# Leaky relu of two attention hops split between ScalarE and GpSimd, two inversions and two copies moved, new orders

## The edit

VectorE's `slope` is gone. The leaky relu e = p + q is now written as 0.2 (p + q) + relu(0.8 (p + q)). ScalarE makes the second part (`steep_part`, one relu per chunk with a column as bias), GpSimd adds the mask's bias to the slanted row (`add_hidden_bias`, both chunks at once), and VectorE's `hide_edges` adds the two and takes the top. One of the two terms, times 0.2, is the same over a whole softmax and is left out (before, it was left out in another form). `keep_residual` goes from ScalarE to GpSimd, `second_input` from ScalarE to VectorE, and the addition of epsilon for norms 1 and 2 from VectorE to GpSimd. Norms 3 and 4 get their inverse root from ScalarE as exp(-0.5 ln(v + eps)) instead of from GpSimd's power; for the last graph's norm 4 that was so before. All PSUM bank tables and the order of the calls on TensorE, VectorE, ScalarE and GpSimd are new.

```diff
+                def add_hidden_bias(b, h):
+
+                    if h == 0:
+                        pool.wait_ge(biased, b + 1)
+                    pool.wait_ge(slanted_ready[h], b + 1)
+                    nc.gpsimd.tensor_tensor(edge[b], slanted[b][:].broadcast_to([128, NC, N]), hidden_bias[:, b], ALU.add).then_inc(veiled[h], 1)
+
                 def invert_std(b, n):
 
+                    pool.wait_ge(averaged[n], b + 1)
+                    nc.gpsimd.tensor_scalar(var_eps[b][:], moments[b][:, :, 1], EPS, None, ALU.add).then_inc(var_ready[n], 1)
                     pool.wait_ge(var_ready[n], b + 1)
                     nc.gpsimd.tensor_tensor(inv_std[b][:], var_eps[b][:], mhalf[:], ALU.pow).then_inc(inv_done[n], 1)
 
-                add_ones_rows(0); value_weights(); spread_value_biases(); code(0); hide(0); code(1); code(2); code(3)
-                add_ones_rows(1); add_ones_rows(2); add_ones_rows(3); hide(1); hide(2); hide(3); invert_std(0, 0)
-                invert_std(1, 0); invert_std(0, 1); invert_std(2, 0); invert_std(1, 1); invert_std(3, 0)
-                invert_std(2, 1); invert_std(3, 1); invert_std(0, 2); invert_std(1, 2); invert_std(0, 3)
-                invert_std(2, 2); invert_std(3, 2); invert_std(1, 3); invert_std(2, 3)
+                def keep_residual(b, f):
+
+                    pool.wait_ge(turned[2 * f], b + 1)
+                    nc.gpsimd.tensor_scalar(ff_res[b], ff_in[b][:], cols[:, COL_ADD + f:COL_ADD + f + 1], None,
+                                            ALU.add).then_inc(res_ready[f], 1)
+
+                value_weights(); add_ones_rows(0); add_ones_rows(1); add_ones_rows(2); add_ones_rows(3)
+                spread_value_biases(); code(0); hide(0); code(1); hide(1); code(2); hide(2); code(3); hide(3)
+                invert_std(0, 0); keep_residual(0, 0); invert_std(0, 1); invert_std(1, 0); add_hidden_bias(0, 0)
+                keep_residual(1, 0); invert_std(2, 0); invert_std(3, 0); keep_residual(2, 0); add_hidden_bias(0, 1)
+                invert_std(1, 1); keep_residual(3, 0); invert_std(2, 1); add_hidden_bias(1, 0); invert_std(3, 1)
+                add_hidden_bias(2, 0); keep_residual(0, 1); add_hidden_bias(1, 1); add_hidden_bias(3, 0)
+                add_hidden_bias(2, 1); add_hidden_bias(3, 1); keep_residual(1, 1); keep_residual(2, 1)
+                keep_residual(3, 1)
...
-                def keep_residual(b, f):
-
-                    act.wait_ge(turned[2 * f], b + 1)
-                    nc.scalar.activation(ff_res[b], ff_in[b][:], ACT.Identity,
-                                         bias=cols[:, COL_ADD + f:COL_ADD + f + 1]).then_inc(res_ready[f], 1)
+                def invert_std(b, n):
+
+                    if b == 0:
+                        act.wait_ge(eps_ready, 1)
+                    act.wait_ge(averaged[n], b + 1)
+                    nc.scalar.activation(log_var[b][:], moments[b][:, :, 1], ACT.Ln, bias=eps_col[:, 0:1]).then_inc(
+                        log_done[n], 1)
+                    act.wait_ge(log_done[n], b + 1)
+                    nc.scalar.activation(inv_std[b][:], log_var[b][:], ACT.Exp, scale=-0.5).then_inc(inv_done[n], 1)
 
                 def invert_last_std():
 
@@ -367,16 +389,25 @@
                                                     (ACT.Gelu, ACT.Relu)[f], bias=cols[:, COL_B1 + FC * f + k:COL_B1 + FC * f + k + 1])
                     last.then_inc(hid_act[f], 1)
 
-                def keep_column(b, h):
+                def keep_columns(b, h):
 
                     act.wait_ge(wh_mm[h], b + 1)
-                    nc.scalar.copy(p_col[:, b, h, :], bank[WH_BANK[h][b]][:, :].rearrange("p (c i) -> p c i", c=NC)[:, :, D + 1]
-                                   ).then_inc(p_ready[h], 1)
+                    nc.scalar.copy(edge_cols[:, b, h], bank[WH_BANK[h][b]][:, :].rearrange("p (c i) -> p c i", c=NC)[:, :, D:GW]
+                                   ).then_inc(cols_ready[h], 1)
 
                 def slant(b, h):
 
                     act.wait_ge(front_mm[h], b + 1)
-                    nc.scalar.mul(slanted[b], bank[FRONT_BANK[h][b]][:, 0:N], SLOPE).then_inc(slanted_ready[h], 1)
+                    nc.scalar.mul(slanted[b][:, 0, :], bank[FRONT_BANK[h][b]][:, 0:N], SLOPE).then_inc(slanted_ready[h], 1)
+
+                def steep_part(b, h):
+
+                    act.wait_ge(cols_ready[h], b + 1)
+                    act.wait_ge(front_mm[h], b + 1)
+                    for c in range(NC):
+                        nc.scalar.activation(steep[b][:, c, :], bank[FRONT_BANK[h][b]][:, 0:N], ACT.Relu,
+                                             bias=edge_cols[:, b, h, c, 1:2], scale=1.0 - SLOPE).then_inc(
+                                                 steep_ready[h], 1)
 
                 def hop_exps(b, h):
 
@@ -386,33 +417,27 @@
                                                     bias=neg_top[b][:, c:c + 1], accum_out=weight_sum[b][:, c:c + 1])
                     last.then_inc(exped[h], 1)
 
-                def second_input(b):
-
-                    act.wait_ge(hop0_mm, b + 1)
-                    nc.scalar.copy(hop_second[b][:], bank[BACK_BANK[b]][:, 0:N]).then_inc(second_in, 1)
...
-                    pe.wait_ge(p_ready[h], b + 1)
+                    pe.wait_ge(cols_ready[h], b + 1)
                     for c in range(NC):
                         last = nc.tensor.transpose(bank[FRONT_BANK[h][b]][:, 128 * c:128 * c + 128],
-                                                   p_col[:, b, h, c:c + 1].to_broadcast([128, 128]), ident[:])
+                                                   edge_cols[:, b, h, c, 0:1].to_broadcast([128, 128]), ident[:])
                     last.then_inc(front_mm[h], 1)
 
...
-                def add_eps(b, n):
-
-                    dve.wait_ge(averaged[n], b + 1)
-                    nc.vector.tensor_scalar(var_eps[b][:], moments[b][:, :, 1], EPS, None, ALU.add).then_inc(var_ready[n], 1)
-
...
-                def slope(b, h):
-
-                    dve.wait_ge(wh_mm[h], b + 1)
-                    dve.wait_ge(slanted_ready[h], b + 1)
-                    for c in range(NC):
-                        mine = bank[WH_BANK[h][b]][:, N * c + D:N * c + D + 1]
-                        nc.vector.scalar_tensor_tensor(out=leaky[b][:, c, :], in0=slanted[b], scalar=mine,
-                                                       in1=bank[FRONT_BANK[h][b]][:, 0:N], op0=ALU.add,
-                                                       op1=ALU.max).then_inc(leaky_done[h], 1)
-
                 def hide_edges(b, h):
 
-                    if h == 0:
-                        dve.wait_ge(biased, b + 1)
-                    for c in range(NC):
-                        dve.wait_ge(leaky_done[h], NC * b + c + 1)
-                        last = nc.vector.tensor_tensor_reduce(edge[b][:, c, :], leaky[b][:, c, :], hidden_bias[:, b, c, :],
+                    dve.wait_ge(veiled[h], b + 1)
+                    for c in range(NC):
+                        dve.wait_ge(steep_ready[h], NC * b + c + 1)
+                        last = nc.vector.tensor_tensor_reduce(edge[b][:, c, :], steep[b][:, c, :], edge[b][:, c, :],
                                                               -1.0, 3.0e38, ALU.add, ALU.min, neg_top[b][:, c:c + 1])
                     last.then_inc(shifted[h], 1)
+
+                def second_input(b):
+
+                    dve.wait_ge(hop0_mm, b + 1)
+                    nc.vector.tensor_copy(hop_second[b][:], bank[BACK_BANK[b]][:, 0:N]).then_inc(second_in, 1)
...
```

More of the change, by code:

```diff
@@ L63 @@
           ("bv", (R, D), F32), ("w_v", (D, R * D), F32), ("rows", (NROWS, D), F32), ("w_late", (D, W_END), F32)]
-Q_BANK = (0, 4, 2, 3)
+Q_BANK = (0, 0, 2, 4)
 K_FIRST_BANK = 1
[L67 to L82, removed]
+V_BANK = (6, 7, 6, 2)
+FLAG_BANK, PREP_BANK, BIAS_BANK = 5, 3, 4
+TURN_MAX_BANK = (5, 6, 6, 7)
+S_BANK = (((0, 2, 3, 4), (1, 5, 6, 7)), ((5, 0, 1, 3), (1, 0, 4, 2)),
+          ((6, 0, 1, 4), (1, 0, 6, 3)), ((0, 1, 4, 2), (2, 4, 1, 7)))
+T_BANK = (((5, 1, 7, 3), (7, 4, 1, 5)), ((2, 6, 3, 0), (3, 6, 2, 5)),
+          ((1, 4, 2, 0), (2, 7, 4, 5)), ((4, 7, 2, 1), (5, 3, 4, 6)))
+MIX_BANK = (7, 5, 0, 1)
+SUM_BANK = ((7, 3, 0, 1), (6, 5, 0, 5), (0, 1, 6, 3), (6, 7, 4, 3))
+TURN_BANK = ((7, 5, 0, 1), (5, 5, 2, 1), (1, 3, 6, 3))
+HID_BANK = (((3, 0), (5, 3), (3, 0), (1, 3)),
+            ((6, 4), (7, 1), (6, 1), (3, 1)))
+WH_BANK = ((2, 3, 2, 0), (2, 3, 5, 4))
+FRONT_BANK = ((3, 1, 5, 5), (0, 1, 7, 1))
+BACK_BANK = (2, 6, 7, 3)
+LAST_BANK = 7
 def build(nc, a, out):
@@ L136, in build @@
         stats, moments = each("stats", [128, NC, 6]), each("moments", [128, NC, 2])
-        var_eps, inv_std = each("var_eps", [128, NC]), each("inv_std", [128, NC])
+        var_eps, log_var, inv_std = each("var_eps", [128, NC]), each("log_var", [128, NC]), each("inv_std", [128, NC])
         ff_in, hop_first, hop_second = (each(n, [128, N]) for n in ("ff_in", "hop_first", "hop_second"))
@@ L141, in build @@
```

(125 more changed lines are left out.)

143 lines of the change are left out of this document (42 added, 101 removed).

## The computation

```python
# layer 0: 8 heads of 16, one value matrix for each relation r = adj
attn = softmax((x @ Wq + bq) @ (x @ Wk + bk)^T / 4)
out = sum over r of (attn * (adj == r)) @ (x @ Wv[r] + bv[r])
x = LN(x + out @ Wo + bo)                  # norm 1
x = LN(x + gelu(x @ W1 + b1) @ W2 + b2)    # norm 2
# layer 1: two hops of graph attention
def gat(h, adj, W, a):
    Wh = h @ W
    e = Wh @ a[:128] + (Wh @ a[128:])^T
    e = leaky_relu(e, 0.2)
    return softmax(where(adj > 0, e, -9e15), axis=1) @ Wh
h = gat(gat(x, adj, W1, a1), adj, W2, a2)
h = LN(x + h)                              # norm 3
h = LN(h + relu(h @ w_ff1 + b_ff1) @ w_ff2 + b_ff2)   # norm 4
```

## Baseline

| what | before |
|---|---|
| time, median of 3 | 115.92 us (115.58 to 116.11) |
| profiled execution | 115.32 us, its span 113.5 us on the slowest core |
| spans of the 8 cores | 111.8 to 113.5 us |
| ScalarE busy | 76.6 us (67%) |
| TensorE's busy tenths | `6999999999799999999999999995989999999800` |
| VectorE's | `5549996999999799989975994697997899676440` |
| ScalarE's | `4127996847476596195899897799669697475410` |
| GpSimd's | `3050499999500950002250022202020220230200` |
| chain that ended last | TensorE 57%, VectorE 15%, ScalarE 11%, DMA 6%, issue 4% |
| VectorE in 24 to 36 us | busy 12.00 of 12.00 us |

### Its profile

One profiled execution on the slowest core, in us unless ns is written; L12 is line 12 of the kernel. 1 busy time (PEld: TensorE's weight loads), 2 busy tenths in 40 slices (PEclk: granted clock), 3 DMA queues, 4 the chain that ended last, 5 costly groups with the idle time before them and its releaser, 6 DMA issues.

```text
span 113.5 us, 2583 instructions; the slowest of 8 cores (111.8 to 113.5 us)
## 1 busy us (share of the span) xinstructions
PE 102.5 (90%) x976; PEld 78.2 (69%) x976; DVE 92.1 (81%) x262; ACT 76.6 (67%) x178; POOL 33.8 (30%) x43
## 2 busy tenths in 40 slices
PE   6999999999799999999999999995989999999800
PEld 6877577665375444697566989983858969989700
DVE  5549996999999799989975994697997899676440
ACT  4127996847476596195899897799669697475410
POOL 3050499999950500002250022202020220230200
PEclk9999999999999999999999999999999999999996
DMA  3999963000000000000000000000000000101020
GB/s 95 197 142 406 326 117 138 0 6 0 0 3 6 3 0 6 0 0 0 6 0 0 6 0 0 0 0 0 3 0 6 0 3 0 46 0 49 30 78 5
DMA packets 2992, 4.75 MB, mean 42 GB/s; under 512 B 288, under 2 KB 1696, under 8 KB 2976
## 3 DMA queue, kind: packets, MB, share of 16 engines
q1 hardware_dynamic: 2976, 4.54, 14.9%
HBM read 4.02 MB, written 0.52 MB: 40 GB/s over the span
## 4 chain that ended last, share of the span: by engine, by line
PE 57%; DVE 15%; ACT 11%; DMA 6%; issue 4%; POOL 1%; SPq 1%; DVEq 0%; ACTq 0%
PE bank L615 12%; PE bank L545 8%; PE bank L628 7%; DMA adj_in<-in_adj_t 6%; PE bank L521 6%; DVE neg_max L854 4%; PE bank L597 3%; DVE probs_one L882 3%; ACT q_eo L385 3%; PE bank L493 3%; PE bank L569 3%; ACT q_eo L282 2%; PE bank L670 2%; PE bank L449 2%; PE bank L651 2%
## 5 line engine op out<-in xcount | busy, mean ns | idle before, releaser
L265 POOL TENSOR_TENSOR inv_std<-var_eps,mhalf 128x2 f32<-128x2 f32 x15 | 12.2, 813 | 61.1 <-DVE var_eps L932 61.1
L330 ACT ACTIVATE probs<-bank 128x512 f32<-128x512 f32 x32 | 16.9, 603 | 7.4 <-PE bank L521 6.2
L854 DVE TENSOR_REDUCE neg_max<-bank 128x2 f32<-128x512 f32 x32 | 20.0, 680 | 1.5 <-PE bank L493 1.5
L882 DVE SCALAR_TENSOR_TENSOR probs_one<-codes,probs 128x1024 f32<-128x1024 int8 x16 | 19.2, 1224 | 0.2 <-issue 0.2
L366 ACT ACTIVATE hid<-bank,first 128x256 f32<-128x256 f32 x32 | 13.2, 471 | 6.2 <-PE bank L615 6.1
L615 PE MATMUL bank<-ff_in,w_late 128*128 128x256 f32 x64 | 16.6, 389 | 0.1
L628 PE MATMUL bank<-w_late,hid 128*128 128x128 f32 x112 | 14.2, 275 | 0.0
L628 PEld LDWEIGHTS bank<-w_late,hid 128*128 128x128 f32 x112 | 13.4, 192 | 0.1
L615 PEld LDWEIGHTS bank<-ff_in,w_late 128*128 128x128 f32 x64 | 11.1, 190 | 2.5 <-issue 0.4
L938 DVE TENSOR_SCALAR norm<-bank,moments,inv_std 128x128 f32<-128x128 f32 x24 | 8.7, 403 | 3.4 <-POOL inv_std L265 3.2
L545 PE MATMUL bank<-probs,v_two 128*32 128x256 f32 x128 | 10.2, 389 | 0.3 <-DVE probs_one L882 0.2
(11 more groups left out here) (110 smaller groups left out, 188.6 us busy)
## 6 DMA issues: line engine op xcount, KB each, us to landing
adj_in<-in_adj_t SPq DMA_DIRECT2D x4, 256.0 KB, 7.5
w_late<-in_w_late SPq DMA_DIRECT2D x2, 512.0 KB, 9.8
w_late<-in_w_late SPq DMA_DIRECT2D x1, 578.0 KB, 8.6
x_rest<-in_x_rest SPq DMA_DIRECT2D x1, 384.0 KB, 3.6
out<-norm SPq DMA_DIRECT2D x3, 128.0 KB, 2.6
first<-in_first SPq DMA_DIRECT2D x1, 271.0 KB, 2.7
wv<-in_w_v SPq DMA_DIRECT2D x2, 128.0 KB, 7.7
bvb<-in_bv SPq DMA_DIRECT2D x1, 256.0 KB, 10.7
```

The costliest lines, as they stand in the source:

```text
L265: nc.gpsimd.tensor_tensor(inv_std[b][:], var_eps[b][:], mhalf[:], ALU.pow).then_inc(inv_done[n], 1)
L330: nc.scalar.activation(probs[:, 4 * c + p, :], bank[T_BANK[b][c][p]][:, :], ACT.Exp).then_inc(exp_done, 1)
L854: nc.vector.tensor_reduce(neg_max[:, b, c, :].rearrange("p (g j s) -> p g j s", j=2, s=DH)[:, p, :, 0], bank[S_BANK[b][c][p]][:, :].rearra ...
L882: nc.vector.scalar_tensor_tensor(out=by_head(probs_one[:, both, :]), in0=here, scalar=1.0, in1=src, op0=ALU.is_equal, op1=ALU.mult).then_i ...
```

## On the chip

Run time went up by 1.2%.

The kernel after takes 117.50 us (median of 4 runs, 117.15 to 117.66), the kernel before 115.98 us. The ratio is 1.0122, 95% interval 1.008 to 1.0164: slower, not faster. In this document times are medians of all executions, and ratios are taken from those in which no group of four cores showed a lower granted clock with a longer time.

A forecast was written before the change was run, and what follows sets the result against it. TensorE was taken to bound the kernel, busy 102.55 of 113.5 us. Of about 4 us of its holes a quarter to a third, about 1.1 us, was to come back, giving 114.8 us, range 112.8 to 117.5.

The forecast's parts named there:

- TensorE bounds the kernel: Whole kernel: TensorE busy 102.55 of 113.5 us; a better order can win at most about 4 us of holes.
- a quarter to a third of 4 us of holes: TensorE's idle time over 12 to 106 us: this share was to come back, about 1.1 us.
- norms and weighing come sooner: VectorE, losing 7.0 us of slopes and the epsilon additions but gaining four copies, was to give norms and weighing sooner.
- each hop gets longer by about 1 us: Transposed column to softmax: 0.96 us of slopes traded for a 1.8 us GpSimd addition, coverable by other graphs' feed-forward matmuls.
- The prices of the moved operations: Estimates: GpSimd additions 1.8 us each, residuals up to 12 us in all, ScalarE relus about 0.47 us each.
- Norms 3 and 4 were to be free of the wait for GpSimd: Norms 3 and 4 were no longer to wait for GpSimd; no separate size given.
- ScalarE was put near 82 us of busy time: ScalarE, gaining relus and inversions and giving away residuals and copies, was to end some 5 us fuller.
- The strongest way to the other side: GpSimd additions over 3 us, residuals queued, TensorE waiting in 72 to 100 us: 117.5 us; slower by over 0.5% had 0.30.

## Review

### Why the prediction was wrong

The forecast was 114.8 us, 1.1 us faster; measured were 117.50 us, for 115.98 us before.

It was said that TensorE bounds the kernel and that holes, its idle times, are what can be won or lost. That was right: its busy time stayed within 0.13 us, and its holes account for 1.62 us of the 1.75 us by which the last matmul moved.

It was said that a quarter to a third of 4 us of holes would come back, as VectorE becomes freer and norms and weighing come sooner. **This is the step that failed.** Between 12 and 106 us the holes grew from 3.95 to 4.98 us, and up to the last matmul from 4.99 to 6.61 us (core 7). VectorE's 3.9 us less of busy time became idle time. The new order was counted as able only to win; what it makes wait, and which graph it puts back, was not weighed.

The main cause is the new order of calls with its banks, which costs more than the moved operations give back: with all operations on their old engines, in the new order, the kernel took 121.88 us, 1.0505 times the kernel before. The moved operations bring 3.8 points of that back: 1.6 by residuals, copies and inversions (1.0505 to 1.0342) and 2.2 by the split of the leaky relu (1.0342 to 1.0122). The two halves don't add: in the old order the split alone costs 2.6%, and all moved operations, as I placed them, 7.45%. So the sum can be read from the other side too: the moved operations cost 7.45% and the new order brings 6.2 points of it back. What is shown is that each list fits its own operations, and that new operations with new lists were together still 1.2% behind the old pair. The 5.05% is the price of this order for old operations, which it wasn't laid out for, and not a property of the order alone; in it is a wait of 0.8 us of TensorE for the old slope to have read a bank.

Where the new order loses is read from the traces, and not shown by a run of its own. TensorE waits for scores, for the mixed values and for norms before 60 us, and has done 0.98 us less by then; with ScalarE's counting pass of graph 1 moved back behind q and k, these holes were 0.44 us smaller on one core and the kernel still took 117.49 us. Graph 0's first hop and graph 3's attention go ahead of graph 1's feed-forward, whose gelu starts 4.75 us later, and graph 2's first hop then starts 2.1 us later. With that order ScalarE loads its table for exp or gelu twice less, 2.6 us, but ScalarE isn't the limit. Whether giving graph 1 its turn back would mend it is open, as no kernel with that alone was run.

The second loss, 0.99 us in 84 to 96 us, hangs on the split. It was said that each hop gets longer by about 1 us and that other graphs' work can cover it. The lengthening was less: from the start of `front` (the edge column spread along a row) to the end of `hide_edges` (VectorE's last step before the exps) a hop took 2.5 us at the shortest before and 2.9 us after, on core 7. But it wasn't covered: with the addition cut to 8 columns, 0.26 us each, the kernel took 115.80 us, 1.0009 times before, so the length of the addition is worth 1.3 us at the end, and TensorE was busy 11.34 us in 84 to 96 us for 10.53. With the short addition each hop was 0.2 to 0.9 us shorter than in the kernel after (2.7 us at the shortest); VectorE's `hide_edges` was shorter too, and no run parts the two.

The prices of the moved operations were sized well or too high. An addition was put at 1.8 us from a 128x128 one of 0.456 us, and took 1.20 us; a residual at up to 1.57 us, and took 1.00 us; the relu at 0.47 us, and took 0.48 us. The 1.57 us was a mean: two such instructions took 0.55 us and two took 2.57 us, these beside VectorE's masking of the attention (L882). One of each in the kernel before, core 7 (start, length):

```profile
19.90 0.55 POOL L246 TENSOR_SCALAR total<-k_f,first 128x256 f32<-128x256 f32 x1
...
20.97 2.57 POOL L246 TENSOR_SCALAR total<-k_f,first 128x256 f32<-128x256 f32 x1
```

Norms 3 and 4 were to be free of the wait for GpSimd. For norm 4 VectorE waited 1.7 us in two places for GpSimd's root before, and 1.5 us in three places for ScalarE's after: the wait moved with the work.

ScalarE was put near 82 us of busy time and had 78.0 us: the two table loads less, 2.6 us, weren't counted.

The strongest way to the other side was named with 117.5 us, which is the measured time, but by additions of over 3 us and residuals queued behind them. That the number fits is luck: the additions are short, and the time came by other ways.

The Trainium skill, page Perfetto Trace Analysis, section Identifying Performance Opportunities, advises to find the gaps of the limiting engine and what releases each. Here the traces bear this out as a start and not more: taking away the named releasers of 0.98 and 0.80 us of TensorE's gaps, with the counting pass moved back, left the kernel at 117.25 us, and gaps of 1.8 us behind ScalarE took their place.

### What to carry to other kernels

Relief of an engine that isn't the limit is worth something only where the limiting engine waits for it; ask of each freed microsecond which wait ends sooner. Where several engines, each with one fixed list, run a chain with interleaved graphs, judge an order by when each graph's chain starts the stretch that sets the end, not by how early the first graph is done. When operations and their order change together, run the mixed pairs, old order with new operations and new order with old ones: what one of them says can turn round in the other, as the split did (2.2 points won in one order, 2.6% lost in the other). A named wait of 1 us on the limiting engine is worth 1 us only if the next link is ready, so take it away before believing it.

### What was not expected of the hardware

A VectorE instruction with both inputs in SBUF, one of the two of a `hide_edges`, was held by GpSimd's addition. Timeline of the kernel after, core 7:

```profile
85.09 2.27 POOL L268 TENSOR_TENSOR hid<-slanted,hidden_bias 128x512 f32<-128x512 f32 x2 [0.71 <-ACT slanted L401]
...
86.52 1.12 DVE L1016 CUSTOM_DVE_ANT_0 hid<-hid 128x256 f32<-128x256 f32 x1 [1.15 <-ACT hid L408]
...
87.57 0.41 DVE L1016 CUSTOM_DVE_ANT_0 hid<-hid 128x256 f32<-128x256 f32 x1
...
87.92 0.41 DVE L1023 COPY hop_second<-bank 128x256 f32<-128x256 f32 x1
...
88.47 0.35 PE L676 MATMUL bank<-w_late,hop_second 128*128 128x130 f32 x1 [0.80 <-DVE hop_second L1023]
```

The one that starts inside the pair of additions takes 1.12 us and ends 0.28 us after them; the next one takes 0.41 us. The Trainium skill, page SBUF — State Buffer, section Who interferes with whom, says that an instruction of VectorE with two SBUF inputs contends with a GpSimd one that reads SBUF, and that the order of issue decides which of the two is blocked; the trace agrees, with the 1.12 for 0.41 us. Of the sixteen such instructions this one and one of 0.61 us beside a residual (60.57 us) are longer, and the other fourteen take 0.41 to 0.43 us. One of these (96.81 us) also began inside a residual (96.23 to 97.20 us) and took 0.41 us, so not every overlap is a hold. With the addition cut to 8 columns the mean falls from 475 to 414 ns. In sum this is 0.9 us of VectorE's time, but 0.7 us of it lie right ahead of the copy for which TensorE waits 0.80 us. What the hold alone is worth no run here says, as the short addition takes away both the hold and the length.

On GpSimd a tensor_scalar of 128x256 with one operation (the residual) took 0.92 us at its shortest, while the one with two operations (the rows of ones, same shape and type) took 0.55 us in the same trace:

```profile
12.18 0.55 POOL L247 TENSOR_SCALAR norm<-k_f,first 128x256 f32<-128x256 f32 x1 [3.93 <-ACT k_f L319]
...
101.49 0.92 POOL L280 TENSOR_SCALAR denom<-ff_in,first 128x256 f32<-128x256 f32 x1 [4.29 <-ACT ff_in L361]
```

A third instruction with one operation (a product, L257) took 0.93 us. Why, no run here says.
